# An attention loop reordered around a ring of three score buffers, its causal mask made of smaller pieces

## The chip, the cores and the metric

The kernel runs on one core of one Trainium2 chip. The metric is the device time of one execution in microseconds. The kernel before takes 550.92 us (median of 3 runs, 549.94 to 554.34).

## The reference, cut to what matters

Four batches of 512 tokens with 128 features go through causal attention, a mixture of experts, a gated scan, and the mixture again. Only the attention is touched by the change:

```python
q = (x @ Wq.T).reshape(b, n, H, HD).transpose(0, 2, 1, 3)   # H = 16 heads of HD = 8, n = 512
k = ...; v = ...
q = _rope(q); k = _rope(k)
add_mask = jnp.where(i[:, None] >= i[None, :], 0.0, -10000.0)
scores = jnp.einsum('bhqd,bhkd->bhqk', q, k) * (1 / HD) + add_mask
attn = jax.nn.softmax(scores, axis=-1)
out = jnp.einsum('bhqk,bhkd->bhqd', attn, v)
x = x + out.transpose(0, 2, 1, 3).reshape(b, n, H * HD) @ Wo.T + bo
```

## The kernel before, in words

Attention works in 32 **pairs** of heads, n = 0 to 31, 8 pairs to a batch. The two heads of a pair lie in the upper and lower 64 rows of the tiles q1T and kT (both called heads_arena in the trace): three bfloat16 parts of each of q and k fill slots 0 to 5 of every group of eight rows, slot 6 and slot 7 were unused, except that rows 62 and 63 of each half carry the row maximum. These rows are brought by DMA, issued on the queue of SyncE (SP): `place` (L603) brings the q and k parts of a batch in 12 transfers, `place_max` (L623) brings a pair's maxima in two.

Per pair there are two passes over the causal half of the scores, each in three units:

- `scores(n, u)` (L1344, mask L1349), queries by keys. VectorE (DVE) takes row maxima from them, `row_max` (L1909), unit 0 being tiles 0 and 1 (128 and 256 keys), unit 1 tile 2, unit 2 tile 3. When all three are taken, `split_max` (L1918) cuts the maxima into two bfloat16 words, `turn_max` (L1360, TensorE, PE) transposes them, `copy_max` (L998, ScalarE, ACT) copies them out and `place_max` places them. The passes "S" run two pairs ahead of "T".
- `scores_T(n, u)` (L1375, mask L1380), keys by queries, with the maximum subtracted through rows 62 and 63. ACT takes the exponential, `exps` (L975), and `weigh_values(n)` (L1400) multiplies all of the pair's probabilities with the values. Every two pairs ACT copies the sums, `take_weighed` (L980), PE turns them, `weighed_T` (L1412), and DVE divides, `divide` (L1926, L1927).

All S and T units, and the projections of the next batches ("xn", "q", "k", "v"), share a **ring of three slots** of two PSUM banks each: the k-th unit in the order of `ring_order()` waits until the reader (DVE for S, ACT for T) of unit k - 3 has finished. The order is written out by hand, and each engine runs its own loop over the pairs in matching order; every engine works its instructions strictly in order.

The mask is added by matmuls of a scaled unit matrix with constant rows: per 128-token tile on the diagonal, two halves r by two heads, 128 columns each.

Beside the pairs lies work of other engines: GpSimd (POOL) rotates and splits q and k of batches 1 to 3 (L766 to L780) and, once the scales are known (`set_scales`, DVE, in pair 15, ending at L1979), cuts the expert weights into parts (L824, L827, 16 pieces); ACT makes the high part of a piece (L1030) at the end of pairs 17 to 30. `find_tops` (L1953) on DVE reads the weights in pairs 2 to 12. `pre_queries` (L1004) and `pre_keys` (L1011) on ACT take q and k of batch 2 at the end of pairs 3 and 4. `SLOTS_IN` says after which pair's maxima SP places parts of a batch: of batch 1 after those of pairs 4 and 5. The first unit of batch 1 is S(8, 0).

## Time and profile before

| | |
|---|---|
| median of three runs | 550.92 us |
| the profiled execution | 554.07 us, span 552.1 us |
| attention pairs, T(0,0) to the last weigh_values | 38.66 to 205.17 us of the span |
| busy, PE / DVE / ACT / POOL | 85% / 76% / 61% / 59% of the span |
| granted TensorE clock | 0.947 in the mean, 1.00 from 12 to 230 us |

"Busy" of PE holds the time that its matmuls are in flight; they are pipelined, so the distance from one row's start to the next is what a matmul costs, and its length is what its reader waits for. In a timeline the number in brackets is the engine's idle time ahead of the row, and what ended it. A row "x4" is four instructions in a stretch.

### The profile page before, as it was taken

How to read it: one execution, taken by the hardware profiler on the slowest of the kernel's cores; microseconds unless marked ns; L12 is line 12 of the kernel's file. 1: busy time of each engine (PE TensorE's matmuls, PEld its weight loads, DVE VectorE, ACT ScalarE, POOL GpSimd, SP SyncE). 2: the span in 40 equal slices, each digit the busy share in tenths (PEclk: the TensorE clock that was granted, in tenths of full speed). 3: DMA queues.
4: the chain of work that ended last, by engine and by line, in shares of the span. 5: the costliest groups of instructions: out<-in, count | busy, mean ns of one | idle time of the engine just before them, and what ended most of it. 6: DMA issues, size and time to landing. Idle time of an engine off the chain costs nothing.

```text
span 552.1 us, 14207 instructions
## 1 busy us (share of the span) xinstructions
PE 470.9 (85%) x4943; PEld 312.1 (57%) x4943; DVE 417.3 (76%) x1138; ACT 334.8 (61%) x509; POOL 326.7 (59%) x327
## 2 busy tenths in 40 slices
PE   6889878989999979789899996988999996988930
PEld 2446555656656646335589892334554653987920
DVE  4668689777877769676289992989799772987936
ACT  1337557657788773547199990446665852977920
POOL 5318596007998885877147873663355771657750
PEclk8999999999999999889899999869998998999985
DMA  4746896442531381111479663999000014896826
GB/s 131 164 176 176 221 224 153 115 111 80 156 99 36 106 244 55 45 45 53 144 219 319 211 221 116 227 179 125 11 30 19 31 53 129 242 276 192 264 80 187
DMA packets 88186, 78.16 MB, mean 142 GB/s; under 512 B 9917, under 2 KB 72790, under 8 KB 88118
## 3 DMA queue, kind: packets, MB, share of 16 engines
q1 hardware_dynamic: 76208, 57.81, 41.1%
q10 hardware_dynamic: 7366, 10.07, 6.1%
q0 software_dynamic: 4544, 9.38, 4.9%
q8 instruction: 41, 0.67, 0.5%
q14 instruction: 27, 0.22, 0.1%
HBM read 39.92 MB, written 30.88 MB: 128 GB/s over the span
## 4 chain that ended last, share of the span: by engine, by line
PE 32%; DVE 9%; issue 4%; DMA 3%; ACT 2%; SPq 1%; POOL 1%; POOLq 0%; DVEq 0%; ACTq 0%
PE ps L1647 9%; PE ps L1661 6%; PE ps L1662 3%; PE ps L1521 3%; PE ps L1598 2%; DMA arena<-y_dram 2%; PE ps L1637 1%; SPq L712 1%; PE ps L1723 1%; PE ps L1733 1%; PE ps L1576 1%; DVE x_all L2193 1%; DVE arena L2137 1%; DVE x_all L2189 1%; DMA y_dram<-arena,goes_to 1%
## 5 line engine op out<-in xcount | busy, mean ns | idle before, releaser
L903 POOL DMA_INDIRECT y_dram<-arena,goes_to x78 | 87.5, 1121 | 61.4 <-DVE goes_to L2152 32.6
L1909 DVE TENSOR_REDUCE max_words<-ps 128x2 f32<-128x256 f32 (+3 forms) x128 | 99.0, 819 | 31.9 <-PE ps L1349 31.7
L975 ACT ACTIVATE probs<-ps 128x768 f32<-128x768 f32 (+1 forms) x96 | 80.7, 881 | 30.1 <-PE ps L1380 29.7
L894 POOL DMA_INDIRECT rows_dram<-probs,idx x64 | 66.5, 1039 | 24.8 <-issue 18.4
L1647 PE MATMUL ps<-arena 128*128 128x128 f16 x936 | 65.3, 220 | 6.0 <-issue 5.2
L1188 ACT ACTIVATE arena<-ps,up_back 128x512 f32<-128x512 f32 x78 | 53.5, 687 | 22.9 <-PE ps L1647 22.8
L1661 PE MATMUL ps<-w,probs 128*128 x312 | 60.0, 273 | 4.4 <-DVE probs L2164 3.9
L2164 DVE SCALAR_TENSOR_TENSOR probs<-arena,hid_scale,probs 128x512 f16<-128x512 f32 x78 | 58.6, 751 | 6.0 <-ACT probs L1193 3.8
L1521 PE MATMUL ps<-w,ident_f 128*128 128x512 f16 x184 | 53.7, 416 | 10.6 <-issue 4.0
L1647 PEld LDWEIGHTS ps<-arena 128*128 128x128 f16 x936 | 55.8, 98 | 7.4 <-issue 7.3
L729 POOL TENSOR_TENSOR rstd<-var_eps,minus_half 128x4 f32<-128x4 f32 x16 | 17.5, 1094 | 70.0 <-DVE var_eps L1876 70.0
L1193 ACT ACTIVATE probs<-arena,hid_scale 128x512 f16<-128x512 f32 x78 | 56.3, 722 | 2.6
L1662 PE MATMUL ps<-w,probs 128*128 x312 | 55.7, 219 | 0.0
L1375 PE MATMUL ps<-heads_arena 64*128 64x512 bf16 (+3 forms) x256 | 37.1, 301 | 10.1 <-ACT probs L975 7.0
L1400 PE MATMUL ps<-probs,v_tok 128*32 128x256 f32 (+3 forms) x512 | 41.2, 437 | 4.2 <-ACT probs L975 3.9
L1344 PE MATMUL ps<-heads_arena 62*128 62x128 bf16 (+3 forms) x256 | 35.6, 299 | 4.1 <-DMA heads_arena<-q_words 3.0
L2172 DVE TENSOR_REDUCE arena<-ps 128x128 f32<-128x256 f32 x78 | 32.7, 419 | 8.1 <-PE ps L1662 8.0
L1521 PEld LDWEIGHTS ps<-w,ident_f 128*128 128x128 f16 x184 | 18.0, 105 | 32.9 <-issue 14.0
L1661 PEld LDWEIGHTS ps<-w,probs 128*128 128x128 f16 x312 | 30.5, 98 | 8.8 <-issue 6.0
L1349 PE MATMUL ps<-mask_qk,neg_eye 64*128 64x128 bf16 x512 | 33.7, 215 | 0.0
L1144 ACT ACTIVATE arena<-ps,b,up_back 128x512 f32<-128x512 f32 x32 | 23.1, 772 | 15.5 <-PE ps L1576 7.8
L1380 PE MATMUL ps<-mask_kq,neg_eye 64*128 64x128 bf16 x512 | 31.6, 216 | 0.0
(235 smaller groups left out, 1044.5 us busy)
## 6 DMA issues: line engine op xcount, KB each, us to landing
arena<-weights_dram SPq DMA_DIRECT2D x78, 256.0 KB
rows_dram<-grids SPq DMA_DIRECT2D x64, 260.0 KB, 4.7
heads_arena<-q_words SPq DMA_DIRECT2D x45, 128.0 KB, 2.5
qk_sb<-rows_dram SPq DMA_DIRECT2D x78, 65.0 KB
arena<-in_w ACTq DMA_DIRECT2D x3, 768.0 KB, 9.2
arena<-in_w ACTq DMA_DIRECT2D x9, 256.0 KB, 3.7
weights_dram<-w SPq DMA_DIRECT2D x2, 1152.0 KB, 8.2
w<-in_last_w ACTq DMA_DIRECT2D x8, 256.0 KB, 4.5
```

Of the source, the lines that this page charges most:

```text
L894: nc.gpsimd.indirect_dma_start(rows_dram[r].ap(), bass.IndirectOffsetOnAxis(ap=idx[:, r, b, t, k:k + 1], axis=0), xrow_words_of(r, b)[:, t ...
L903: nc.gpsimd.indirect_dma_start(y_dram.ap(), bass.IndirectOffsetOnAxis(ap=goes_to[:, n % AT_GO:n % AT_GO + 1], axis=0), y_t[:, n % YT, :], ...
L975: nc.scalar.activation(probs[:, n % 2, :, PROB_AT[u]:PROB_AT[u] + size], ps[:, of:of + 2, 0:size], ACT.Exp).then_inc(slot_free[slot_of(("T ...
L1188: nc.scalar.activation(hid_t[:, n % HT, :], ps[:, of, :], ACT.Gelu, scale=up_back[:]).then_inc(bank_free[of], 1)
L1193: nc.scalar.activation(hid16_t[:, n % HT, 0, :], hid_t[:, n % HT, :], ACT.Identity, scale=hid_scale[:]).then_inc(high_t_ready, 1)
L1400: mm = pe.matmul(ps[group:group + OW, PV_BANK, j * P:L], v_flat[:, at_v:at_v + OW], probs[:, n % 2, h, at[j]:at[j] + L - P * j], start=(p ...
L1521: pe.matmul(ps[:, to, :], ident_f16[:], w1[:, 0, 0, :], start=True, stop=True, skip_group_check=True)
L1647: mm = pe.matmul(ps[:, to, c * P:(c + 1) * P], w1t[:, s % WT, w, c * P:(c + 1) * P], xgT[:, n % GT, v, :], start=((w, v) == (0, 0)), stop= ...
L1661: pe.matmul(halves, hid16_t[:, n % HT, 0, c * P:(c + 1) * P], parts, start=(c == 0), stop=False, skip_group_check=True)
L1662: mm = pe.matmul(halves[:, 0, :], hid16_t[:, n % HT, 1, c * P:(c + 1) * P], parts[:, 0, :], start=False, stop=(c == C - 1), skip_group_che ...
L1909: ins = nc.vector.tensor_reduce(max_words[:, n % 2, :, t], ps[:, of:of + 2, o:o + keys], AX.X, ALU.max)
L2164: nc.vector.scalar_tensor_tensor(hid16_t[:, n % HT, 1, :], hid_t[:, n % HT, :], hid_scale[:], hid16_t[:, n % HT, 0, :], ALU.mult, ALU.subt ...
```

## The change

Five things are edited.

- **Order of the ring.** S(n+2, 0) is issued one pair earlier, ahead of T(n-1, 2). S and T units now alternate: S(n+2,1), T(n,0), S(n+2,2), T(n,1), S(n+3,0), T(n,2). `weigh_values(n-1)` stands behind S(n+2,2) instead of ahead of T(n,0).
- **Maxima.** `turn_max(n+2)` stands at the end of pair n on PE (before: `turn_max(n+1)` near its start), `copy_max(n+2)` on ACT between `exps(n,1)` and `exps(n,2)` (before: `copy_max(n+1)` ahead of all), and `weighed_T` at the end of the pair, waiting for that copy.
- **DVE.** `row_max(n+3,0)` is taken in pair n; `divide` and `attention_post` stand behind `find_tops` and the statistics.
- **Mask.** The 64 by 64 block of each diagonal tile that is wholly shut off is now made by the heads' own matmul: slot 6 of q1T and kT holds constant rows, brought by two DMAs of 128 KB per buffer (`half_rows`). The mask matmuls keep two 64 by 64 triangles per tile: 64 columns instead of 128, and units of two tiles take both in one matmul (columns 2 x 64).
- **SP.** `half_rows` precedes the first placings, and again in pair 3; batch 1 is placed after the maxima of pairs 5 and 6 instead of 4 and 5. The arrival of weights is counted in three semaphores instead of nine.

```diff
 PARTS = len(Q_SLOTS)
+HALF_SLOT = 6
+HALF_ROWS_IN = 3
...
-SLOTS_IN = {4: (1, 0, 6), 5: (1, 6, 12), ...}
+SLOTS_IN = {5: (1, 0, 6), 6: (1, 6, 12), ...}
...
+            def half_rows(b):
+                for heads, rows in ((kT, upper_keys_in), (q1T, lower_queries_in)):
+                    sp.dma_start(heads[HALF_SLOT::HD, b], rows.unsqueeze(1).broadcast_to([2 * HD, HP, L])).then_inc(half_rows_in, 16)
             sp.wait_ge(heads_set, 2)
+            half_rows(0)
...
             for n in range(PAIRS):
                 place_max(n)
+                if n == HALF_ROWS_IN:
+                    sp.wait_ge(heads_set, 4)
+                    half_rows(1)
                 if n in SLOTS_IN:
                     place_some(*SLOTS_IN[n])
...
+            copy_max(1)
             for n in range(PAIRS):                    # ACT
-                if n + 1 < PAIRS:
-                    copy_max(n + 1)
+                exps(n, 0)
                 if n >= 2 and n % 2 == 0:
                     take_weighed(n // 2 - 1)
-                exps(n, 0)
                 exps(n, 1)
+                if n + 2 < PAIRS:
+                    copy_max(n + 2)
                 exps(n, 2)
...
+            def mask_diagonals(to, first, tiles, mask):
+                for r in range(2):
+                    for h in range(2):
+                        rows = slice(W2 * h, W2 * h + W2)
+                        of = ps[:, to + h, :].rearrange("p (i c) -> p i c", c=P)[:, first:first + 2 * tiles - 1:2, W2 * r:W2 * (r + 1)]
+                        mm = pe.matmul(of, neg_eye[rows, r, :], mask[rows, r, :].unsqueeze(1).broadcast_to([W2, tiles, W2]),
+                                       start=False, stop=(r == 1), skip_group_check=True)
...
             def weighed_T(g):
-                pe.wait_ge(max_copied, min(2 * g + 4, PAIRS))
+                pe.wait_ge(max_copied, min(2 * g + 5, PAIRS))
...
+            scores(2, 0)
+            turn_max(1)
             for n in range(PAIRS):                    # PE
                 if ahead:
-                    scores(n + 2, 0)
                     scores(n + 2, 1)
-                if n + 1 < PAIRS:
-                    turn_max(n + 1)
-                if n >= 1:
-                    weigh_values(n - 1)
                 scores_T(n, 0)
                 if ahead:
                     scores(n + 2, 2)
+                if n >= 1:
+                    weigh_values(n - 1)
                 scores_T(n, 1)
+                if n + 3 < PAIRS:
+                    scores(n + 3, 0)
+                scores_T(n, 2)
+                if ahead:
+                    turn_max(n + 2)
                 if n >= 2 and n % 2 == 0:
                     weighed_T(n // 2 - 1)
-                scores_T(n, 2)
...
+            row_max(2, 0)
             for n in range(PAIRS):                    # DVE
                 if ahead:
-                    for u in range(3):
-                        row_max(n + 2, u)
+                    row_max(n + 2, 1)
+                    row_max(n + 2, 2)
                     split_max(n + 2)
-                if n >= 2 and n % 2 == 0:
-                    divide(n // 2 - 1)
+                if n + 3 < PAIRS:
+                    row_max(n + 3, 0)
...
+                if n >= 2 and n % 2 == 0:
+                    divide(n // 2 - 1)
```

On TensorE, an even pair before, from the last S unit ahead of it (L1344, L1349) over the turned maxima (L1360) and the weighed values (L1400) to T(n,0) (L1375, L1380) and T(n,1):

```order
L1344 MATMUL ps<-heads_arena 128x384 x2
L1349 MATMUL ps<-mask_qk,neg_eye 128x128 x4
L1360 MATMUL ps<-ident,max_words 16x128
L1400 MATMUL ps<-probs,v_tok 32x512 x2
L1400 MATMUL ps<-probs,v_tok 32x384 x2
L1400 MATMUL ps<-probs,v_tok 32x256 x2
L1400 MATMUL ps<-probs,v_tok 32x128 x2
L1375 MATMUL ps<-heads_arena 128x512 x2
L1380 MATMUL ps<-mask_kq,neg_eye 128x128 x4
L1344 MATMUL ps<-heads_arena 128x512 x2
L1349 MATMUL ps<-mask_qk,neg_eye 128x128 x4
L1375 MATMUL ps<-heads_arena 128x384 x2
```

The same engine now, a whole even pair without its weighed values (which stand between the third and the fourth unit), S units L1374, T units L1402, masks L1358, maxima L1387, `weighed_T` L1435:

```order
L1374 MATMUL ps<-heads_arena 128x384 x2
L1358 MATMUL ps<-mask_qk,neg_eye 128x64 x4
L1402 MATMUL ps<-heads_arena 128x512 x2
...
L1402 MATMUL ps<-heads_arena 128x384 x2
L1358 MATMUL ps<-mask_kq,neg_eye 128x64 x4
L1374 MATMUL ps<-heads_arena 128x128 x2
L1374 MATMUL ps<-heads_arena 128x256 x2
L1358 MATMUL ps<-mask_qk,neg_eye 128x2x64 x4
L1402 MATMUL ps<-heads_arena 128x256 x2
L1402 MATMUL ps<-heads_arena 128x128 x2
L1358 MATMUL ps<-mask_kq,neg_eye 128x2x64 x4
L1387 MATMUL ps<-ident,max_words 16x128
L1435 MATMUL ps<-fold,weighed 128x64 x4
```

The mask matmuls are half as wide, a unit of two tiles has four of them instead of eight, the weighed values moved behind S(n+2,2), and the maxima and `weighed_T` went to the pair's end.

On ScalarE, pair 4 before, from its copy of the maxima (of pair 5) over `take_weighed` and the exponentials to `pre_keys`:

```order
L998 COPY max_rows<-ps 16x128
L980 COPY weighed<-ps 128x512
L975 ACTIVATE probs<-ps 128x2x512
L975 ACTIVATE probs<-ps 128x2x384 x2
L1011 COPY q_words<-ps 128x1024
```

and now, from `pre_queries` of pair 3 on (L1021; L992 is `exps`, L997 `take_weighed`, L1015 `copy_max`, here of pair 6, L1028 `pre_keys`):

```order
L1021 ACTIVATE q_words<-ps 128x1024
L1051 DMA arena<-in_w 128x512
L1054 DMA w<-in_last_w 128x512
L992 ACTIVATE probs<-ps 128x2x512
L997 COPY weighed<-ps 128x512
L992 ACTIVATE probs<-ps 128x2x384
L1015 COPY max_rows<-ps 16x128
L992 ACTIVATE probs<-ps 128x2x384
L1028 COPY q_words<-ps 128x1024
```

The copy stands behind two exponentials and `take_weighed`, and the last exponential behind the copy. On SP, the maxima of pair 4 and what follows, before:

```order
L623 DMA heads_arena<-max_rows 2x4x128 x2
L603 DMA heads_arena<-q_words 16x8x512 x6
L628 DMA rows_dram<-grids 128x4x130
L623 DMA heads_arena<-max_rows 2x4x128 x2
L603 DMA heads_arena<-q_words 16x8x512 x6
```

and now, from the maxima of pair 3 on:

```order
L637 DMA heads_arena<-max_rows 2x4x128 x2
L616 DMA heads_arena<-in_upper_keys 16x8x512
L616 DMA heads_arena<-in_lower_queries 16x8x512
L642 DMA rows_dram<-grids 128x4x130 x2
L637 DMA heads_arena<-max_rows 2x4x128 x2
L642 DMA rows_dram<-grids 128x4x130 x2
L637 DMA heads_arena<-max_rows 2x4x128 x2
L612 DMA heads_arena<-q_words 16x8x512 x6
L642 DMA rows_dram<-grids 128x4x130
L637 DMA heads_arena<-max_rows 2x4x128 x2
L612 DMA heads_arena<-q_words 16x8x512 x6
```

The second half of batch 1's placings now stands behind the maxima of pair 6, which ACT copies in pair 4.

## Rows read from the trace of the kernel before

**Rows 1.** Waits of 30 to 190 us: who waited for whom, us, times, longest.

```profile
ACT probs L975 <- PE ps L1380: 27.4, 32, 2.3
DVE max_words L1909 <- PE ps L1349: 25.7, 38, 1.7
```

**Rows 2.** Timeline of PE, pairs 23 and 24: start, length, instruction, idle before.

```profile
163.22 0.39 PE L1375 MATMUL ps<-heads_arena 64*128 64x512 bf16 x2
164.84 0.28 PE L1375 MATMUL ps<-heads_arena 64*128 64x256 bf16 x2 [0.51 <-ACT probs L975]
...
168.56 1.10 PE L1412 MATMUL ps<-fold,weighed 128*128 128x64 f32 x8
...
171.16 1.29 PE L1400 MATMUL ps<-probs,v_tok 128*32 128x512 f32 x16 [0.17 <-ACT probs L975]
172.38 0.39 PE L1375 MATMUL ps<-heads_arena 64*128 64x512 bf16 x2
...
172.72 0.38 PE L1344 MATMUL ps<-heads_arena 62*128 62x512 bf16 x2
```

**Rows 3.** Timeline of PE, four bfloat16 matmuls of 32 to 8 columns.

```profile
217.94 0.24 PE L1567 MATMUL ps<-sel,counts 128*128 128x32 bf16 x4
```

**Rows 4.** Timeline of ACT, pair 24.

```profile
167.67 0.59 ACT L980 COPY weighed<-ps 128x512 f32<-128x512 f32 x1 [0.61 <-PE ps L1400]
168.16 1.73 ACT L975 ACTIVATE probs<-ps 128x1024 f32<-128x1024 f32 x2
170.21 0.81 ACT L975 ACTIVATE probs<-ps 128x768 f32<-128x768 f32 x1 [0.32 <-PE ps L1380]
...
171.58 0.24 ACT L998 COPY max_rows<-ps 16x128 bf16<-16x128 bf16 x1
```

**Rows 5.** Timeline of DVE, the row maxima of pair 27.

```profile
170.60 1.89 DVE L1909 TENSOR_REDUCE max_words<-ps 128x2 f32<-128x256 f32 x3 [0.18 <-PE ps L1349]
173.25 1.23 DVE L1909 TENSOR_REDUCE max_words<-ps 128x2 f32<-128x1024 f32 x1 [0.76 <-PE ps L1349]
```

**Rows 6.** `split_max` by its source line: durations in ns, shortest, median, longest.

```profile
L1918 DVE TENSOR_TENSOR max_words<-max_words x32: 170/172/792, 30.3 to 194.2; 128x8 bf16<-128x8 f32 x32
```

**Rows 7.** Timeline of ACT at the end of pair 3.

```profile
59.76 1.02 ACT L1004 ACTIVATE q_words<-ps 128x1024 f32<-128x1024 f32 x1 [2.82 <-POOL q_words L780]
```

**Rows 8.** Timeline of SP's DMA issues, pairs 4 and 5.

```profile
61.00 1.15 SPq L623 DMA_DIRECT2D heads_arena<-max_rows  x2
62.25 4.55 SPq L603 DMA_DIRECT2D heads_arena<-q_words  x6
```

**Rows 9.** Timeline of PE: S(8,0) and T(6,0).

```profile
70.94 0.23 PE L1344 MATMUL ps<-heads_arena 62*128 62x128 bf16 x2 [1.42 <-DMA heads_arena<-q_words]
...
73.93 0.39 PE L1375 MATMUL ps<-heads_arena 64*128 64x512 bf16 x2 [0.91 <-DMA heads_arena<-max_rows]
```

**Rows 10.** Timeline of POOL: its first work behind the scales, and behind the last piece.

```profile
127.64 1.28 POOL L748 TENSOR_TENSOR x_all<-x_all,bo 128x512 f32<-128x512 f32 x1 [8.72 <-DVE down_back L1979]
...
203.79 3.08 POOL L729 TENSOR_TENSOR rstd<-var_eps,minus_half 128x4 f32<-128x4 f32 x3
```

**Rows 11.** Waits of 127 to 206 us.

```profile
POOL arena L824 <- ACT w L1030: 4.6, 5, 1.4
```

**Rows 12.** Timeline of PE, T(15,0) and T(30,0).

```profile
124.43 0.39 PE L1375 MATMUL ps<-heads_arena 64*128 64x512 bf16 x2
...
196.27 0.39 PE L1375 MATMUL ps<-heads_arena 64*128 64x512 bf16 x2
```

**Rows 13.** Timeline of DVE behind the pairs: the division in pair 30, the next normalization.

```profile
198.26 0.26 DVE L1926 RECIPROCAL rec<-ps 128x16 f32<-128x16 f32 x1 [3.63 <-PE ps L1412]
...
204.88 4.44 DVE L1882 TENSOR_SCALAR heads_arena<-x_all,mean,rstd 128x128 f32<-128x128 f32 x12
```

**Rows 14.** Timeline of PE and a window (PE, PEld, DVE, ACT, POOL busy, PEclk): a long wait.

```profile
344.04 6.33 PE L1521 MATMUL ps<-w,ident_f 128*128 128x512 f16 x15 [3.13 <-DMA arena<-y_dram]
...
343.20:349.90 6.70, 5.87 (x14) 2.11 (x15) 5.53 (x25) 0.40 (x2) 1.73 (x3) 0.50 0.96 278
```

## What was predicted

> **What bounds the kernel now.** I read the page first, then the waits of the attention stretch, then timelines of two plain pairs on PE, ACT and DVE, then what POOL and SP do beside them. In the waits, ACT stands 27.4 us for T units and DVE 25.7 us for S units [rows 1], in a stretch in which the page has PE busy nine tenths: no engine is full, each waits in turn. In pairs 23 and 24 the rhythm of two plain pairs (one has `weighed_T`) shows: T(23,0) at 163.22, T(25,0) at 172.38, so **9.16 us for two** [rows 2]. In them PE idles 0.51 ahead of a T unit because the exponential of T(n,0) isn't done (the ring is three deep), and 0.17 ahead of the weighed values. While PE works off two S units in a row and then 1.2 us of weighed values (171.16 to 172.38), ACT has no T unit.
>
> **The mask.** A T unit of 512 columns with its mask takes 172.72 - 172.38 = 0.34 [rows 2]; 512 columns at 2.4 GHz are 0.21, so a tile's four mask matmuls of 128 columns, two heads side by side, cost 0.12. With 64 columns each they would cost 0.06 if the step follows the columns. The trace bounds it from below [rows 3]: four matmuls of 32 to 8 columns lie in 0.24, most of it the last one's own length, so the three steps between them are 0.08 at most, under 0.03 each; the other end is no gain, a step as now. I take 0.06: it lies between, and the columns have governed every step so far. A unit of two tiles then takes 0.11 for its masks instead of 0.23, a unit of one 0.06 instead of 0.12: per pair 2 x (0.12 + 0.06 + 0.06) = 0.45 of PE, 14 us over 32 pairs. Most of it is off the path, as the next part shows. The strided outputs of the two-tile masks have no row. The Trainium skill (PSUM — Partial Sum Buffer, Specifications) says that any non-contiguous access pattern slows matmuls significantly; by it these units would gain nothing and the sum would be some 1.5 us longer, and no trace here shows it.
>
> **The new order in two plain pairs.** I laid it out: unit by unit, each at the later of its engine's turn and its release. Durations: S and T units 0.22 to 0.28 on PE; weighed values 1.22, `weighed_T` 1.04 [rows 2]; unit's end to reader's start 0.20 (a matmul is in flight that long behind its issue: the lengths of 0.28 in [rows 2] against steps of 0.12 and less), reader's end to the next unit 0.06, an estimate from the same timelines; exponentials 1.03 and 0.81, the next one starting some 0.1 before the end, `take_weighed` 0.59 likewise, copy 0.24 [rows 4]; row maxima 0.98 for unit 0, 0.95, 1.23 [rows 5]; split 0.17 [rows 6]. From S(n+2,1) of an odd pair:
>
> - DVE ends the division late, since `weighed_T` now stands at the end of the even pair: row maxima of unit 1 from 0.57, of unit 2 from 1.43 to 2.66.
> - Split to 2.96, turn 3.02, copy 3.28 to 3.52; ACT's third exponential stands **behind the copy**: 3.38 to 4.19.
> - Even pair: T(n,0) at 3.96, S(n+2,2), which needs the slot of that exponential, at 4.25; weighed values 4.53 to 5.75; `take_weighed` 5.90, second exponential 6.38, copy 7.09 to 7.33; `weighed_T`, behind the copy, 7.39 to 8.43. Then the odd pair begins again.
>
> So **8.43 for two pairs, against 9.16**: 0.73 won, no more, because the path runs in a circle through DVE, PE, ACT and PE again, and PE idles about 0.8 ahead of `weighed_T`. The masks lie in it with 0.1 to 0.2. The split took up to 0.79 [rows 6]; from pair 17 on, where POOL is busy, it takes 0.2 longer in the mean of its rows, and once in two pairs it is on the path: 0.53 won there.
>
> **Batch 1 comes late.** ACT reaches `pre_queries` of batch 2 at the end of pair 3 and waits 2.82 for POOL, to 59.76 [rows 7]. That time is set by POOL's chain, not by the pairs, so whatever the first pairs win is lost here; and POOL's start waits for statistics that now stand behind one more row maximum, some 0.8 later: 60.5. Before, the copy of pair 5's maxima followed at once, SP issued them at 61.00 and batch 1's second placings from 62.25 to 66.80 [rows 8], and S(8,0) began at 70.94 after a wait of 1.42 for them [rows 9]. Now SP needs the copy of pair **6**, which stands in pair 4 behind `pre_queries` (0.95), the exponential (0.92), the weighed values that `take_weighed` waits for, and the second exponential: 64.5 by the same bookkeeping, 3.8 later, and S(8,0) at 74.7. PE would be ready at 70.9 by the bookkeeping (pair 4's projection and `weighed_T` come first). T(6,0) then comes 1.55 behind S(8,0), not 2.99, since the weighed values no longer stand between: 76.25 against 73.93, **+2.3**. Bounds: none of it, if landing is quicker with the part that is placed early, and +4.
>
> **Pairs 6 to 14** hold 4.5 double pairs: 4.5 x 0.73 = 3.3 won, and 0.8 more since statistics and projections fall into DVE's and PE's new pauses: T(15,0), before at 124.43 [rows 12], comes 2.3 - 4.1 = **-1.8**. **Pairs 15 to 29**: 7.5 x 0.53 = 4.0, T(30,0), before at 196.27, at **-5.8**. **The end**: in pair 30 `weighed_T` moves behind the T units, so the division comes about 3.7 behind T(30,0) instead of 1.99 (198.26 - 196.27), and the norms and the applying at 204.88 hang on it [rows 13]: +1.7. Sum: **-4.1**.
>
> **POOL as a floor.** From the scales (127.64) to its next norm (203.79) POOL has 76.2 us with 4.6 of waits for ACT [rows 10, 11], so 71.5 of work that nothing here shortens, and the norm at 204.88 follows it by 0.1. `set_scales` now stands behind one more row maximum, 1.4 later in its pair: scales at -1.8 + 1.4 = -0.4, POOL's end at best -5.0. The -4.1 just fits under it; more than another microsecond can't be had in the late pairs.
>
> **The rest costs nothing**: `half_rows(0)` is issued when SP would wait for the first q parts; the second two issues (1.2 us) in pair 3 stand ahead of nothing but fills and maxima placed two pairs early; fewer semaphores change no wait. If the cover of the maxima went, T units would wait as the 0.91 in rows 9; that wait I expect gone. The copy's slot in PSUM, the sums' slot and the order of `divide` add waits that are already in the bookkeeping.
>
> **Sum.** The profiled execution is 554.07, so 549.97; the median of the runs shown is 3.15 lower: 550.92 - 4.1 = **546.8**.
>
> **Rivals.**
>
> - *The circle is looser than my bookkeeping and early batches land sooner* (25%). For it: 51 us of waits [rows 1] and 0.8 of spare PE per double pair. Against: the copy ahead of the third exponential. S(8,0) without delay gives T(15,0) at -4.1 or a little better, scales at -3, POOL's floor at -7.6 to -8: **542.5**.
> - *The long early wait lets PE's clock fall* (13%). PE would stand 3.8 us at S(8,0). A wait of 3.13 ended at 344.04, and the granted clock over 343.2 to 349.9 was 0.50 [rows 14], the lower level, 1.2 GHz; a wait of 1.42 at 70.94 was followed by 1.00. Work of two pairs on PE, 6.7 us of units, would take up to twice as long in part: +3.5, **550.3**. The Trainium skill (TensorE: Matmul & The Clock Gate, Why this matters for your kernels) says that PE should have no idle gaps over about 3 us between bursts, or the clock returns to half; the rows at 344 agree.
> - *Nothing won* (8%): the cycle is 8.86, then the gain of 11 cycles (3.3) pays the 2.3 and the 1.7 less what pairs 6 to 14 add: **551**.
> - *Slower* (12%): the path through split, turn, copy and third exponential, which was off the path before, has become the clock of the loop. It decides from a double pair of 8.86 us on. If the split is as long as its longest, 0.79 [rows 6], in both pairs (+1.24), or the copy waits behind more of ACT's weight pieces, the cycle is 9.5: 11 x 0.34 = 3.7 + 1.6 + 1.7 = +7.0, **558**. For it speaks that POOL is busy nine tenths from 140 us on and the split is long just then; against it that in an even pair the split has 0.5 to spare.
>
> **Numbers.** My forecast has 42%, with a range of its own of 544 to 550. A measurement of this kernel tells about 1% from no change, 5.5 us: faster is below 545.4, slower above 556.4. Below 545.4 lie the first rival and a quarter of my own case: 0.35. Above 556.4 the last: 0.12. The rest, 0.53, is within 1%. The range 540.5 to 554 leaves out the last rival and a tail of the first.
>
> **What would show it.** Right: two plain pairs 8.4 to 8.7 us apart on PE; idle of some 0.8 ahead of `weighed_T`, ended by ACT's copy; mask steps of 0.06 for a one-tile unit; a wait of 3 to 4 us at S(8,0) for batch 1's DMA; POOL's waits for ACT under 1 us in sum; T(30,0) near 190.5. Wrong: S(8,0) without a wait (then 542 to 544), a granted clock of 0.5 near 75 us, or third exponentials that end later than 4.2 us into the odd pair. Everything behind 205 us should keep its durations; if it moves by more than 1 us against its own start, the difference is not the attention's.

## The result, and the profile after

The change is slower: **559.79 us** (median of 4 runs, 556.99 to 564.44; a fourth run of the kernel before makes its median 552.51), 1.0111 times the kernel before (95% interval 1.0058 to 1.0165): a small loss, but clear of the noise. The forecast was 546.8, the range 540.5 to 554. The profiled execution took 559.59, span 557.7, which is 5.5 more than the span before. Some executions of every kernel here come out slower; the ratios leave these out, the medians in us do not, and the profiles of e5, e6 and e8 are of such executions.

Where the time goes, in starts of T(n,0) and of the applying behind the pairs (timelines of PE and DVE, us of the span):

| | before | after | difference | forecast |
|---|---|---|---|---|
| T(0,0) | 38.7 | 39.7 | +1.0 | 0 |
| T(6,0) | 73.9 | 76.5 | +2.6 | +2.3 |
| T(8,0) | 83.1 | 86.8 | +3.7 | |
| T(15,0) | 124.4 | 129.4 | +4.9 | -1.8 |
| T(30,0) | 196.3 | 199.7 | +3.4 | -5.8 |
| the applying | 204.9 | 210.7 | +5.8 | -4.1 |
| applying to the end of the span | 347.3 | 347.0 | -0.2 | 0 |

What stands behind the attention kept its length in these two profiles, so the whole difference between them is made ahead of 210.7. (Over all profiles that stretch is between 344.3 and 353.4 long, so for the others the applying says more than the span.) Two plain pairs in the timeline of PE after (it answers to [rows 2]; S units L1374, T units L1402, masks L1358, maxima L1387, `weighed_T` L1435):

```profile
169.12 0.38 PE L1402 MATMUL ps<-heads_arena 64*128 64x512 bf16 x2
...
171.15 0.22 PE L1358 MATMUL ps<-mask_kq,neg_eye 64*128 64x64 bf16 x4
171.21 0.33 PE L1374 MATMUL ps<-heads_arena 62*128 62x128 bf16 x4
...
175.28 0.28 PE L1358 MATMUL ps<-mask_qk,neg_eye 64*128 64x128 bf16 x4
175.40 0.33 PE L1402 MATMUL ps<-heads_arena 64*128 64x256 bf16 x4
...
176.55 1.08 PE L1435 MATMUL ps<-fold,weighed 128*128 128x64 f32 x8 [0.56 <-issue]
...
177.80 0.38 PE L1402 MATMUL ps<-heads_arena 64*128 64x512 bf16 x2
```

T(23,0) to T(25,0) is 8.68 against 9.16. A one-tile mask takes 0.06 (171.15 to 171.21), a two-tile mask with its strided output 0.12 (175.28 to 175.40). PE idles 0.56 ahead of `weighed_T`. The row only says "issue", but ACT's timeline has the copy of the maxima, for which `weighed_T` waits, ending at 176.46:

```profile
175.51 0.82 ACT L992 ACTIVATE probs<-ps 128x768 f32<-128x768 f32 x1
176.22 0.24 ACT L1015 COPY max_rows<-ps 16x128 bf16<-16x128 bf16 x1
176.36 0.79 ACT L992 ACTIVATE probs<-ps 128x768 f32<-128x768 f32 x1
```

The early pairs, in the timeline of PE after: S(6,2) in pair 4, S(8,0), and T(6,0) (they answer to [rows 9]); then SP's second placings [rows 8] and ACT's `pre_queries` [rows 7]:

```profile
62.69 0.39 PE L1374 MATMUL ps<-heads_arena 62*128 62x512 bf16 x2 [1.80 <-ACT q_words L1021]
...
74.95 0.34 PE L1374 MATMUL ps<-heads_arena 62*128 62x128 bf16 x4 [3.05 <-issue]
...
76.52 0.61 PE L1402 MATMUL ps<-heads_arena 64*128 64x512 bf16 x2
```
```profile
67.12 3.83 SPq L612 DMA_DIRECT2D heads_arena<-q_words  x6
```
```profile
61.61 1.02 ACT L1021 ACTIVATE q_words<-ps 128x1024 f32<-128x1024 f32 x1 [2.24 <-POOL q_words L797]
```

S(8,0) begins at 74.95 (forecast 74.7) behind a wait of 3.05. Windows of the same trace (length, busy PE, PEld, DVE, ACT, POOL with their counts, PEclk, DMA share, GB/s) show the clock at 1.2 GHz right behind it, and once more near 28 us:

```profile
27.90:34.80 6.90, 5.93 (x28) 2.24 (x26) 3.07 (x6) 1.86 (x3) 1.51 (x2) 0.51 0.78 287
...
75.80:79.20 3.40, 3.25 (x29) 1.54 (x32) 3.40 (x6) 1.98 (x3) 3.26 (x4) 0.50 0.48 122
```

The end, in the timelines of DVE and POOL and the waits from 128 to 212 us (they answer to [rows 10, 11, 13]):

```profile
204.07 0.26 DVE L1952 RECIPROCAL rec<-ps 128x16 f32<-128x16 f32 x1 [4.56 <-PE ps L1435]
...
210.58 0.16 DVE L1902 SCALAR_TENSOR_TENSOR var_eps<-sq_sum,mean_dif 128x4 f32<-128x4 f32 x1
210.66 3.54 DVE L1908 TENSOR_SCALAR heads_arena<-x_all,mean,rstd 128x128 f32<-128x128 f32 x8
```
```profile
134.44 1.28 POOL L765 TENSOR_TENSOR x_all<-x_all,bo 128x512 f32<-128x512 f32 x1 [8.85 <-DVE down_back L2005]
...
208.47 2.06 POOL L746 TENSOR_TENSOR rstd<-var_eps,minus_half 128x4 f32<-128x4 f32 x2
210.82 1.04 POOL L746 TENSOR_TENSOR rstd<-var_eps,minus_half 128x4 f32<-128x4 f32 x1 [0.29 <-DVE var_eps L1902]
```
```profile
POOL arena L841 <- ACT w L1047: 2.7, 4, 0.9
```

POOL begins behind the scales at 134.44 instead of 127.64 [rows 10] and is done 74.0 later (76.2 before, with 2.7 of waits instead of 4.6). Two floors lie close together at the applying: POOL's norms, 1.03 each from 208.47 on, of which the first would be done at 209.5, and DVE's own statistics, which follow the division of 204.07 without a pause and end at 210.74. DVE's come last: POOL waits 0.29 for them ahead of its third norm.

### The profile page after: what moved, and what is told of

Read it like the earlier page. It is cut to its first block, busy times and chain, and to the rows that moved or that the text cites. A ratio compares the mean times of both kernels' runs of the same rounds, so it can differ in the third digit from the quotient of the medians.

```text
span 557.7 us, 13696 instructions
## 1 busy us (share of the span) xinstructions
PE 463.2 (83%) x4685; PEld 300.8 (54%) x4687; DVE 419.2 (75%) x1138; ACT 334.0 (60%) x509; POOL 325.0 (58%) x327
## 4 chain that ended last, share of the span: by engine, by line
PE 31%; DVE 9%; issue 5%; DMA 3%; ACT 2%; SPq 1%; POOL 1%; POOLq 0%; DVEq 0%; ACTq 0%
PE ps L1673 9%; PE ps L1687 6%; PE ps L1688 3%; PE ps L1547 3%; PE ps L1624 2%; DMA arena<-y_dram 2%; PE ps L1663 1%; SPq L729 1%; PE ps L1759 1%; PE ps L1602 1%; DVE arena L2166 1%; DVE x_all L2222 1%; DMA y_dram<-arena,goes_to 1%; PE ps L1637 1%; PE ps L1749 1%
## 5 line engine op out<-in xcount | busy, mean ns | idle before, releaser
L992 ACT ACTIVATE probs<-ps 128x768 f32<-128x768 f32 (+1 forms) x96 | 83.7, 875 | 27.8 <-PE ps L1358 27.3
L911 POOL DMA_INDIRECT rows_dram<-probs,idx x64 | 65.2, 1018 | 24.8 <-issue 18.1
L1374 PE MATMUL ps<-heads_arena 62*128 62x128 bf16 (+3 forms) x256 | 34.5, 309 | 12.1 <-issue 3.1
L1402 PE MATMUL ps<-heads_arena 64*128 64x512 bf16 (+3 forms) x256 | 33.5, 302 | 5.6 <-DVE max_words L1935 5.2
L1547 PEld LDWEIGHTS ps<-w,ident_f 128*128 128x128 f16 x184 | 17.2, 104 | 34.0 <-issue 11.8
L1687 PEld LDWEIGHTS ps<-w,probs 128*128 128x128 f16 x312 | 30.5, 98 | 8.8 <-issue 6.1
L1688 PEld LDWEIGHTS ps<-w,probs 128*128 128x128 f16 x312 | 30.5, 98 | 0.0
L1423 PEld LDWEIGHTS ps<-probs,v_tok 128*32 128x32 f32 x512 | 19.5, 110 | 17.2 <-issue 7.1
```

Of the source, the lines that this page charges most:

```text
L911: nc.gpsimd.indirect_dma_start(rows_dram[r].ap(), bass.IndirectOffsetOnAxis(ap=idx[:, r, b, t, k:k + 1], axis=0), xrow_words_of(r, b)[:, t ...
L992: nc.scalar.activation(probs[:, n % 2, :, PROB_AT[u]:PROB_AT[u] + size], ps[:, of:of + 2, 0:size], ACT.Exp).then_inc(slot_free[slot_of(("T ...
L1423: mm = pe.matmul(ps[group:group + OW, PV_BANK, j * P:L], v_flat[:, at_v:at_v + OW], probs[:, n % 2, h, at[j]:at[j] + L - P * j], start=(p ...
L1547: pe.matmul(ps[:, to, :], ident_f16[:], w1[:, 0, 0, :], start=True, stop=True, skip_group_check=True)
L1687: pe.matmul(halves, hid16_t[:, n % HT, 0, c * P:(c + 1) * P], parts, start=(c == 0), stop=False, skip_group_check=True)
L1688: mm = pe.matmul(halves[:, 0, :], hid16_t[:, n % HT, 1, c * P:(c + 1) * P], parts[:, 0, :], start=False, stop=(c == C - 1), skip_group_che ...
```

## The experiments

Each ran on a chip beside the kernel before, whose medians there were 554.2 (e1 to e4), 553.3 (e5 to e8), 554.0 (e9 to e12) and 553.5 us (e13 to e15), 17 runs each. Lengths are between starts of T(n,0) in the profiled execution; "scales" is the start of DVE's last instruction for them.

| kernel | T(8,0) | 8 to 15 | 15 to 30 | scales | applying | ratio to before, 95% |
|---|---|---|---|---|---|---|
| before | 83.1 | 41.3 | 71.8 | 127.4 | 204.9 | 1 |
| after | 86.8 | 42.6 | 70.3 | 134.2 | 210.7 | 1.0111, 1.0058 to 1.0165 |
| e1 masks alone | 84.3 | 40.2 | 68.5 | 127.3 | 202.4 | 0.9956, 0.9916 to 0.9995 |
| e2 order alone | 86.6 | 43.4 | 72.6 | 134.8 | 213.5 | 1.0197, 1.0148 to 1.0245 |
| e3 placed early | 84.3 | 43.3 | 70.9 | 132.4 | 209.4 | 1.0165, 1.0103 to 1.0227 |
| e4 sums early | 89.8 | 43.0 | 72.5 | 137.1 | 216.8 | 1.0305, 1.0250 to 1.0359 |
| e5 ring alone | 86.6 | 44.6 | 79.7 | 134.9 | 220.3 | 1.0274, 1.0218 to 1.0331 |
| e6 values first | 91.4 | 46.3 | 93.3 | 141.5 | 240.9 | 1.0616, 1.0556 to 1.0677 |
| e7 copy last | 90.5 | 46.5 | 77.0 | 143.1 | 225.2 | 1.0344, 1.0289 to 1.0398 |
| e8 masks awake | 82.1 | 40.1 | 68.6 | 125.0 | 200.2 | 0.9928, 0.9884 to 0.9972 |
| e9 values behind | 82.7 | 46.0 | 73.2 | 132.4 | 213.0 | 1.0145, 1.0094 to 1.0195 |
| e10 maxima two ahead | 89.5 | 48.9 | 89.2 | 141.7 | 237.3 | 1.0675, 1.0607 to 1.0744 |
| e11 maxima one ahead | 83.0 | 41.5 | 69.3 | 128.7 | 205.2 | 1.0062, 1.0019 to 1.0105 |
| e12 after awake | 86.3 | 42.6 | 69.8 | 133.7 | 209.7 | 1.0120, 1.0065 to 1.0175 |
| e13 sums next pair | 87.1 | 41.7 | 68.9 | 132.9 | 208.6 | 1.0080, 1.0044 to 1.0117 |
| e14 masks, values split | 82.8 | 43.2 | 75.4 | 128.8 | 211.0 | 1.0118, 1.0063 to 1.0173 |
| e15 end early | 86.5 | 42.6 | 69.8 | 133.9 | 210.3 | 1.0149, 1.0087 to 1.0212 |

**e1 and e2: the two halves of the change.** e1 is the change with the order of before (the diff of the order undone, narrow masks and constant rows kept); e2 is the kernel before with the new order.

> The kernel before with the narrow masks and constant rows alone, in the old order of all loops. Theory (the masks do nothing for the end, the order costs): PE gets about 0.45 us a pair back, but in the old order PE is what the plain pair is made of (8.47 of 9.16 us of two pairs), so here the saving should show: two plain pairs near 8.4 to 8.7 us, T(30,0) some 8 us earlier than in the kernel before, capped by GpSimd's work behind the scales; ratio 0.985 to 0.99. Rival (a step of 64 columns or the strided output isn't cheaper in truth, or the constant rows cost something at the start): ratio 0.998 to 1.01.

> The kernel before with the new order of all loops alone, masks as they were (128 columns, no constant rows). Theory (the order is what made it slower): 0.45 us a pair more on PE than in the changed kernel, part of it on the path; ratio to before 1.012 to 1.025. Rival (the constant rows and masks made it slower, the order gains): ratio below 1.0.

e1: 551.59 us. The masks alone win, if barely clear of 1 and by less than either number of the theory: they take the plain pairs T(23,0) to T(25,0) from 9.16 to 8.77, and T(30,0) comes 3.3 earlier, not 8. Its timeline of PE has the wait for the exponential ahead of T(23,2) as before, a little longer (0.62 against 0.51):

```profile
161.53 0.39 PE L1398 MATMUL ps<-heads_arena 64*128 64x512 bf16 x2
...
163.10 0.34 PE L1398 MATMUL ps<-heads_arena 64*128 64x256 bf16 x4 [0.62 <-ACT probs L989]
...
170.30 0.39 PE L1398 MATMUL ps<-heads_arena 64*128 64x512 bf16 x2
```

e2: 564.6 us. The order alone loses 2%, as the theory has it, and its T(23,0) to T(25,0) is 9.13, hardly better than the 9.16 before. Its loss and the masks' win add up to about the change (1.0197 - 0.0044 = 1.015, against 1.011).

**e3: batch 1 placed as before.**

```diff
-SLOTS_IN = {5: (1, 0, 6), 6: (1, 6, 12), ...}
+SLOTS_IN = {4: (1, 0, 6), 5: (1, 6, 12), ...}
```

> The changed kernel with batch 1 placed after the maxima of pairs 4 and 5, as before, instead of 5 and 6. Theory (3.05 us of wait at S(8,0) and the half clock of 3.4 us behind it are about 4 us of the loss): the wait goes to under 0.5 us, no clock of 0.5 near 75 us, T(8,0) 3 to 4 us earlier than 86.8; the end 3 to 4 us earlier than the changed kernel, ratio to before 1.003 to 1.006. Rival (the wait only takes the place of waits that come later, or the landing is bound by the transfers' traffic and not by the time of issue): T(15,0) as in the changed kernel, 129.4, ratio 1.009 to 1.013.

S(8,0) no longer waits and T(6,0) is at 73.1, T(8,0) at 84.3; but 8 to 15 takes 43.3 (the clock is at 0.5 from 78.5 and from 95.6, 3.4 each), and T(30,0) comes only 1.3 earlier. 561.1 us: the late placing is real, but removing it did not make the kernel faster. Part of why lies in the clock: from T(8,0) to T(15,0) PE needs 36.9 outside of its waits with the second low window in it, 35.2 in the change without one. What the placing is worth at an equal clock stays open.

**e4: `weighed_T` and the division where they were.** In pair n, `weighed_T` ahead of T(n,2) and the turned maxima, the division ahead of `row_max(n+3,0)`.

> The changed kernel with weighed_T ahead of T(n,2) and of the turned maxima, and with divide ahead of row_max(n+3,0) on VectorE: weighed_T no longer waits for the copy of the maxima. Theory (PE's idle 0.56 ahead of weighed_T in each even pair is on the path, and in pair 30 the division ends late): two plain pairs 8.2 to 8.4 us instead of 8.68, the division in pair 30 about 1 us sooner, ratio to the changed kernel 0.992 to 0.995. Rival (the turned maxima now wait for the division, and ScalarE's third exponential with them): two plain pairs 8.7 or more, ratio to the changed kernel 1.0 or more.

570.3 us, worse: PE waits 2.7 for the division ahead of the maxima and 1.2 for the weighed copy from T(15,0) to T(30,0). Of its 6.2 us behind the change at the applying, 3.0 are there at T(8,0) already: S(8,0) waited 4.30, and the clock was at 0.5 for 6.8 us from 76.1 on. The change's own place is the better one in its order.

**e5, e6, e7: one piece of the new order undone at a time.** e5 keeps the alternating ring alone; e6 and e7 are the change with:

```diff
                 if ahead:
                     scores(n + 2, 1)
+                if n >= 1:
+                    weigh_values(n - 1)
                 scores_T(n, 0)
                 if ahead:
                     scores(n + 2, 2)
-                if n >= 1:
-                    weigh_values(n - 1)
```
```diff
                 exps(n, 1)
-                if n + 2 < PAIRS:
-                    copy_max(n + 2)
                 exps(n, 2)
+                if n + 2 < PAIRS:
+                    copy_max(n + 2)
```

> Masks and constant rows as in the change, S and T units alternating with S(n+3,0) one pair earlier and its row maximum behind the split, but the maxima turned and copied one pair ahead as before, the weighed values ahead of T(n,0), weighed_T ahead of T(n,2), the division ahead of the tops, batch 1 placed after pairs 4 and 5. Theory A (the loss of pairs 6 to 14 comes from moving the weighed values and the maxima's copy, not from the alternating ring): T(8,0) to T(15,0) under 41.0 us (41.34 before, 42.59 in the change), T(30,0) about 192, time 548 to 552 against 554 before. Theory B (the early S(n+3,0) itself is the loss: DVE takes one more row maximum ahead of the statistics, the scales and the norms): scales at 130 or later, T(8,0) to T(15,0) at 42 or more, time 556 to 561.

> The change with one edit: weigh_values(n-1) stands ahead of T(n,0) again instead of behind S(n+2,2). Theory A (behind S(n+2,2) the weighed values no longer cover PE's wait for ACT's copy of a projection): the waits of S(n+2,2) for ACT's q_words in pairs 4 to 14 fall from 0.5 to 1.8 us to under 0.3, T(8,0) to T(15,0) comes to about 41.3 us (42.59 in the change), time 3 us under the change, about 557. Theory B (the order of the weighed values is no cause; ACT gets its T units later when 1.2 us of weighed values stand ahead of them): T(8,0) to T(15,0) stays at 42.5 or more, plain double pairs lengthen from 8.7 to 9.2 us, time 2 to 4 us over the change, about 564.

> The change with one edit: the copy of the turned maxima of pair n+2 stands on ACT behind the third exponential instead of ahead of it. Theory A (the circle of the prediction: split, turn, copy, third exponential sets the cycle when POOL lengthens the split): T(15,0) to T(30,0) falls from 70.35 to 66 to 68 us, time 3 us under the change, about 558. Theory B (the copy costs no more than its own 0.24 us and the late weighed_T, which waits for it, is what costs): weighed_T waits 0.8 longer each second pair, T(15,0) to T(30,0) 70.5 to 73, time the same as the change or 2 us over it, 561 to 563.

570.9, 590.8 and 574.2 us: the first theory of all three falls, and the losses exceed the rivals' numbers too. From T(15,0) to T(30,0) PE waits 14.9 for probabilities in e5 and 12.9 in e6, against 0.4 in the change: with the ring alternating, every S unit takes the slot of a T unit and waits for its exponential, and 1.2 us of values in front of T(n,0) is more than three slots cover. These waits are not the whole of e6's loss. Its window from T(15,0) to T(30,0):

```profile
137.70:230.90 93.20, 74.61 (x933) 43.59 (x929) 54.93 (x96) 55.24 (x86) 64.47 (x71) 0.88 0.28 77
```

The clock is at 0.5 for 22.8 us in it, and PE's time outside of its waits is 75.4 against 62.8 in the change, so more than half of the 22.9 us that the stretch grew by is PE's own work and not its waits. In e7, PE's waits over the same pairs:

```profile
PE ps L1435 <- issue: 7.9, 7, 1.3
```

The copy ahead of the third exponential was the lesser evil; `weighed_T` waits for it either way, 3.5 in the change and 7.9 here. Of the 6.7 us that T(15,0) to T(30,0) grew by, PE's waits in sum are 2.7; the other 3.9 are PE's time outside of them, with the clock at 0.5 for 11.1 us of the stretch.

**e8: the clock at the start.** e1 with fillers:

```diff
                 scores(0, u)
+            warm_up(2)
             pre_tokens(1)
             scores(1, 0)
+            warm_up(3)
             turn_max(0)
```

> The masks of 64 columns and constant rows alone, in the order of before, with five filler products of TensorE added at the start of attention: two behind S(0,*), three ahead of the first turned maxima. Theory A (every kernel with the narrow masks shows a granted clock of 0.50 for 6.8 us from 27 to 28 us, since PE stands longer idle ahead of the first maxima; the fillers keep it up): no low window at 27 to 34 us, T(0,0) at 38.6 instead of 39.4, T(30,0) 0.8 to 1 us under the 193.0 of masks alone, time 1 us under it. Theory B (the low clock there has another cause, or what it costs is lost again at the wait for POOL before pair 4): T(4,0) not earlier than 61.3, time the same as masks alone, 551 to 552.

Windows of e1 and of e8:

```profile
27.30:34.10 6.80, 6.12 (x25) 2.42 (x26) 2.97 (x6) 1.50 (x3) 1.79 (x2) 0.50 0.83 308
```
```profile
27.30:34.10 6.80, 5.70 (x34) 2.71 (x36) 5.03 (x7) 1.86 (x3) 1.99 (x2) 1.00 0.86 320
```

T(0,0) is at 37.8 instead of 39.4, T(30,0) at 190.8 instead of 193.0: theory A. The gain in the time, 0.9928 against 0.9956, is inside both intervals; the single profile lost it again behind 208 us, where its clock was at 0.5 for 13.7 us. This is the **fastest version**, ahead of both kernels by its interval. It takes 548.70 us beside 553.23 in the runs that the ratio compares (552.69 beside 553.26 in all).

**e9 and e10: one piece of the new order put into the old ring** (both with the narrow masks): the weighed values behind S(n+2,2) in e9; the maxima turned and copied two pairs ahead, with `weighed_T` and the division at the pair's end, in e10.

> Narrow masks in the old ring (S(n+2,0) and S(n+2,1) together, T(n,1) and T(n,2) together), maxima one pair ahead as before, and one thing of the new order: weigh_values(n-1) behind S(n+2,2), take_weighed behind the first exponential. Theory A (moving the weighed values is the loss): T(8,0) to T(15,0) 42 us or more against 40.2 with masks alone, T(15,0) to T(30,0) over 70, time 558 to 563. Theory B (the loss needs the alternating ring or the early maxima; values that stand behind S(n+2,2) give ACT its T unit earlier): T(15,0) to T(30,0) 66 to 68.5, the 5.5 us of PE's waits for probabilities nearly gone, time 548 to 551.

> Narrow masks in the old ring, weighed values ahead of T(n,0) as before, and one thing of the new order: maxima turned and copied two pairs ahead, the copy between the second and the third exponential, weighed_T and the division at the end of the pair. Theory A (the circle split, turn, copy, third exponential and weighed_T's wait for the copy are the loss): waits of 0.4 to 1.3 us ahead of weighed_T in every even pair, T(15,0) to T(30,0) 70 to 74 against 68.5 with masks alone, time 556 to 562. Theory B (the maxima two pairs ahead cost nothing in a ring that has two S units early): T(15,0) to T(30,0) 68 to 69, time 550 to 552.

562.4 and 591.5 us: theory A of e9, and more than theory A of e10 allowed. In e9, ACT gets the weighed copy late, so `weighed_T` waits 3.6 from T(15,0) to T(30,0); in e10 PE waits 6.8 for splits and 11.4 for probabilities, and the clock is at 0.5 for 11.8 us of that stretch. Neither piece pays by itself; with e5 this says that the pieces cost less together than alone.

**e11: the change without its maxima part.** Maxima one pair ahead, `weighed_T` ahead of T(n,2), batch 1 placed after pairs 4 and 5; ring and values as in the change.

> The change without its maxima part: ring alternating, weighed values behind S(n+2,2), row maximum of S(n+3,0) early, but maxima turned and copied one pair ahead, weighed_T ahead of T(n,2), batch 1 placed after pairs 4 and 5. Theory A (the maxima part is what costs the change its gain): T(15,0) to T(30,0) 66 to 68.5, no wait ahead of weighed_T, scales near 128, time 548 to 552. Theory B (the alternating ring costs by itself: each S unit stands alone behind a T unit, DVE and ACT in turn hold its slot): T(15,0) to T(30,0) 70 to 73, time 559 to 563, no better than the change.

557.3 us, 1.0062, between the numbers of the two theories: T(8,0) 3.8 earlier than in the change, 1.1 less in each of the two next stretches, scales 5.5 earlier. At the applying that is 5.4 of the 8.2 us between the change and masks alone; in the times it is 0.5% of 1.5%, with intervals that overlap. So the maxima part, with its late placing of batch 1, is a large piece of the loss. But 15 to 30 is still 0.8 above masks alone, and 8 to 15 is 1.3 above.

**e12: the change kept awake.** The fillers of e8, and twelve products of 512 columns into the ring's slot while PE waits at S(8,0).

> The change with filler products of TensorE and nothing else: two behind S(0,*), three ahead of the first turned maxima, twelve while PE waits for batch 1 ahead of S(8,0). They do no work of the kernel. Theory A (the granted clock of 0.50 at 28.0 and at 75.8 costs 1.0 and 2.2 us, and only that): no low window at 28 and 76, T(0,0) 38.2, T(8,0) at about 83.5 instead of 86.8, what stands behind it keeps its lengths, time 3 us under the change, 556 to 557. Theory B (the clock is not what T(6,0) to T(8,0) loses: the wait for batch 1 leaves ACT and DVE empty and they fill again slowly): S(8,0) at 74.5 to 75 and T(8,0) at 86 or later with the clock at 1.00, time the same as the change.

PE's timeline of e12 at S(8,0), and the windows ahead of and behind the fall:

```profile
70.06 2.75 PE L1367 MATMUL ps<-heads_arena 62*128 62x512 bf16 x12
74.02 0.34 PE L1378 MATMUL ps<-heads_arena 62*128 62x128 bf16 x4 [1.21 <-DMA heads_arena<-q_words]
...
76.44 2.36 PE L1427 MATMUL ps<-probs,v_tok 128*32 128x512 f32 x16
```
```profile
72.70:76.10 3.40, 1.83 (x32) 1.16 (x33) 1.59 (x3) 0.97 (x3) 3.26 (x4) 1.00 0.16 36
76.10:79.50 3.40, 3.40 (x34) 1.64 (x32) 3.06 (x5) 1.63 (x3) 3.25 (x4) 0.51 0.99 294
```

The low window at 28 us is gone and T(4,0) is 1.7 earlier (58.8), but S(8,0) only 0.9, since it waits for batch 1's transfers; the clock falls at 76.1 all the same. Of the 1.7, 1.0 is left at the applying, and the time, 561.2 us, doesn't show it (in its profile the clock is at 0.5 for 17.1 us from 216 us on). What that fall costs by itself stays open, since the fillers did not prevent it.

**e13: no wait for the copy.** `weighed_T` moved from the end of the even pair to behind S(n+3,1) of the next, its division between the two row maxima there.

```diff
                     scores(n + 2, 1)
+                if n >= 3 and n % 2 == 1:
+                    weighed_T(n // 2 - 1)
...
-                if n >= 2 and n % 2 == 0:
-                    weighed_T(n // 2 - 1)
```

> The change with weighed_T moved from the end of the even pair to behind S(n+3,1) of the odd pair, its division to between the two row maxima of that pair. Theory A (PE's wait ahead of weighed_T for the copy, 3.5 us from pair 15 to 29 and 1.8 from 8 to 14, is the price of the maxima part): that wait gone, T(15,0) to T(30,0) 67 us against 70.35, time 4 us under the change, about 556. Theory B (the wait only stands where PE would wait anyway, for the third exponential or a row maximum; and the division now stands ahead of the third row maximum): PE's waits for DVE grow from 2.6 to 5 or more, T(15,0) to T(30,0) 70 to 72, time 559 to 562.

The wait is gone, here from T(23,0) to T(25,0) in its timeline of PE, 8.49 apart:

```profile
167.92 0.39 PE L1402 MATMUL ps<-heads_arena 64*128 64x512 bf16 x2
...
175.04 0.34 PE L1374 MATMUL ps<-heads_arena 62*128 62x384 bf16 x2 [0.40 <-ACT probs L992]
...
175.37 1.10 PE L1435 MATMUL ps<-fold,weighed 128*128 128x64 f32 x8
176.41 0.39 PE L1402 MATMUL ps<-heads_arena 64*128 64x512 bf16 x2
```

15 to 30 takes 1.4 less, 8 to 15 0.9 less; 557.7 us, 1.0080. So 2.3 of the 5.3 us of that wait were price, the rest came back as waits for probabilities (3.1 instead of 0.4, from T(15,0) to T(30,0)): between the two theories. The longer waits for DVE that B expected did not come (1.5 instead of 2.6).

**e14: the values in two halves, in the old ring** (on e8).

```diff
-                    weigh_values(n - 1)
+                    weigh_values(n - 1, (0, 1))
                 scores_T(n, 0)
                 if ahead:
                     scores(n + 2, 2)
+                if n >= 1:
+                    weigh_values(n - 1, (2, 3))
```

> Narrow masks, fillers at the start, the old ring and the old maxima, and the weighed values of a pair in two halves: eight products ahead of T(n,0), eight behind S(n+2,2), the copy of the weighed values on ACT behind the first exponential. Theory A (T(n,0) comes 0.6 earlier, so ACT starves less and PE's waits for probabilities, 5.5 us from pair 15 to 29, shrink to 2): T(15,0) to T(30,0) 65 to 66.5 against 68.6 with masks and fillers, time 4 us under them, near 547. Theory B (as with the whole of the values behind S(n+2,2), a later copy of the weighed values makes weighed_T wait, and T(n,1) comes later by what T(n,0) wins): waits for the weighed copy of 2 to 4 us, T(15,0) to T(30,0) 69 to 72, time 552 to 558.

559.4 us. PE's waits for probabilities did fall, from 5.5 to 2.3, and those for the weighed copy rose to 3.7, as rival B says. But 15 to 30 grew by 6.7 with waits that were the same in sum (6.5 against 6.7), more than B's 72. Most of it is the products themselves, in its timeline of PE:

```profile
155.95 1.05 PE L1419 MATMUL ps<-probs,v_tok 128*32 128x512 f32 x8 [0.34 <-ACT probs L989]
156.94 0.39 PE L1398 MATMUL ps<-heads_arena 64*128 64x512 bf16 x2
...
157.60 0.63 PE L1419 MATMUL ps<-probs,v_tok 128*32 128x256 f32 x8
158.16 0.34 PE L1398 MATMUL ps<-heads_arena 64*128 64x384 bf16 x2
```

Eight and eight take 0.99 + 0.56 = 1.55, the sixteen together 1.22 [rows 2] (the trace counts two for each product of the kernel). Over 15 pairs that is 5.0 of the 6.9 that PE's time outside of waits grew by; the other 1.9 isn't worked out.

**e15: `weighed_T` of pair 30 ahead of T(30,2), nowhere else.**

> The change with one edit in one pair: weighed_T of pair 30 ahead of T(30,2). Theory A (the late division is what puts the applying 11.0 us behind T(30,0) instead of 8.6): division at T(30,0) + 2.6, applying at T(30,0) + 9.2, 1.5 to 2 us won there, time 558. Theory B (the applying waits for POOL, whose work follows the scales, and not for the division): applying still 10.5 to 11 behind T(30,0), time the same as the change, 559 to 561.

Division 4.35 behind T(30,0) (4.36 in the change), applying 11.3 behind it (10.95); 561.1 us. Nothing was won, and neither theory is tested by it, since the division did not move: `weighed_T` could not start, because it waits for ACT's weighed copy, which follows the weighed values, and these stand behind T(30,0) and wait 0.67 for probabilities. The other kernels tell the two places apart. The division comes 1.99 behind T(30,0) with both as before (masks alone, e5), 3.25 with `weighed_T` alone at the pair's end (e10), 3.99 and 4.48 with the values alone behind S(n+2,2) (e11, e9). So the place of the values makes the end late, and once it has, that of `weighed_T` adds only 0.4.

## Why the prediction was wrong

It said -4.1 us for the profiled execution, and +5.8 was measured at the applying: 9.9 off. By its own steps:

- **Masks: right in the step, wrong in worth.** The steps of 0.06 and 0.12 are as forecast. The sentence "most of it is off the path" failed. In e1 the masks alone took 0.39 from two plain pairs and 3.3 from pairs 15 to 29, where PE's time outside of waits (the length less the waits in its timeline) fell from 66.7 to 62.1 and its waits rose only from 5.2 to 6.4. That is 0.30 a pair, where 0.45 was forecast (and 2 x (0.12 + 0.06 + 0.06) is 0.48); pauses under 0.15 are not listed as waits and are part of the 62.1.
- **The plain cycle: right, credited to the wrong edit.** Forecast 8.43, or 8.63 with the long split; measured 8.68, with the forecast wait ahead of `weighed_T` (0.56, forecast 0.8). But masks in the old order give 8.77. I laid out by hand only the new order with the new masks, never the old order with them, so I missed that 0.39 of the measured 0.48 come without any reordering. The order's own worth in the best pairs is 0.09.
- **Pairs 6 to 14: the step that failed, -4.1 forecast, +2.3 measured** (T(6,0) to T(15,0): 52.8 against 50.5). I multiplied the plain cycle's gain by 4.5 and added 0.8 because projections and statistics would fall into pauses. There are hardly plain pairs in that stretch. T(8,0) to T(15,0) is 1.1 shorter with masks alone and 1.3 longer in the change, so the order costs 2.4. All of it is waiting: PE's time outside of its waits is 35.15 in both, its waits are 7.4 in the change and 5.1 with masks alone. PE's waits from T(8,0) to T(15,0), the six longest of the change, then those of masks alone (there S units are L1370, T units L1398, values L1419, `weighed_T` L1431):

```profile
PE ps L1402 <- DVE max_words L1935: 2.4, 6, 0.6
PE ps L1435 <- issue: 1.8, 4, 0.6
PE ps L1374 <- ACT probs L992: 0.9, 2, 0.7
PE ps L1387 <- DVE max_words L1944: 0.9, 1, 0.9
PE ps L1374 <- ACT q_words L1021: 0.5, 1, 0.5
PE ps L1374 <- ACT q_words L1028: 0.5, 1, 0.5
```
```profile
PE ps L1398 <- DVE max_words L1928: 1.4, 4, 0.4
PE ps L1370 <- DVE max_words L1928: 1.3, 3, 0.7
PE ps L1398 <- ACT probs L989: 0.9, 2, 0.6
PE ps L1419 <- ACT probs L989: 0.7, 2, 0.3
PE ps L1439 <- DVE max_words L1928: 0.5, 1, 0.5
PE ps L1431 <- ACT weighed L994: 0.4, 1, 0.4
```

  `weighed_T` waits 1.4 more, PE waits 1.0 for ACT's copies of projections and 0.9 for a split ahead of the turned maxima, where masks alone have none of either; the waits for row maxima and probabilities are 1.1 less. The forecast had the first in its cycle and the other two, for these pairs, at nothing. By the runs, the maxima part holds 1.1 of the 2.4 (e11), of which the wait for the copy is 0.9 (e13). The rest goes with ring and values. The waits for projections follow the place of the values: e9, which has them behind S(n+2,2) in the old ring, shows 0.7 of them in these pairs, masks alone and e6, with the values ahead of T(n,0), none (in pair 4 of the change such a wait is 1.80, at 62.69). What they cost by themselves no run isolates: e6 lost far more elsewhere.
- **Batch 1 late: right, with luck in the number.** S(8,0) at 74.95 and T(6,0) +2.6 against 74.7 and +2.3. Two misses cancel: SP began the second placings 4.9 later than before (67.12 against 62.25, [rows 8]), not 3.8, since `pre_queries` began 1.85 later and not 0.8; and S(8,0) followed them by 7.8 instead of 8.7. Of the change's late T(8,0), 2.5 (e3) hang on the placing.
- **The clock rival was half right.** The clock fell behind the wait of 3.05, and T(6,0) to T(8,0) took 10.3 instead of 9.2 in e11, the same ring with other maxima and without the low clock: about 1 of the 3.5 that I gave it. The Trainium skill (TensorE: Matmul & The Clock Gate, Why this matters for your kernels) names idle gaps of some 3 us as what lets the clock return to half. The fall in the change fits that, the one in e12 behind a wait of 1.21 does not. The low clock near 28 us, in no term of mine, costs 1.7 at T(0,0) by e8, and is why the change's T(0,0) is 1.0 late (38.0 in e12, without it) though its S(0,0) is 0.7 early. It is in 11 of the 12 profiles of kernels with narrow masks and no fillers, in none with wide masks or fillers, and not in e9, though e9 gives PE the same work as masks alone up to T(0,0): one profile of a kernel does not settle what its clock does there.
- **Pairs 15 to 29: -4.0 forecast, -1.5 measured.** Masks alone give -3.3, so the order takes 1.8 back. I had one value for all double pairs. Masks alone do have one, 8.77 for those from 19, 20, 21, 22 and 23; in the change the same take 9.0, 9.2, 9.5, 9.0 and 8.7. The 8.68 that agrees with my cycle is the best of them and not the rule.
- **The end: +1.7 forecast, +2.3 measured**, right in size; its reason, the place of `weighed_T`, is the smaller part (+1.3 in e10), and the place of the values, which the forecast did not count here, the larger (+2.0 in e11; see e15).
- **POOL's floor: right as a mechanism, at a wrong time.** It runs from the scales: in the change POOL is done 74.0 behind its start. Scales at -0.4 were forecast, +6.8 measured, of which T(15,0) is 4.9 and the later place in the pair 1.9 (1.4 forecast). By that floor at most 1.2 us more of gain in pairs 15 to 29 could have reached the end (209.5 against 210.66).
- **The slower rival** was named for the split in the circle. It has part of the cause: the 32 splits take 12.8 us in sum, 11.1 before, and PE waits 0.9 for one of them in pairs 8 to 14 and 1.1 for four in pairs 15 to 29, against none and 0.3 with masks alone. But its sign, double pairs of 9.5 throughout, did not come, and the waits for projections were in no rival. That the reordered loop would come out slower stood at 12%.
- **Slips in the sums**, none of which moves the forecast: the waits of [rows 1] are 53.1 in sum, not 51; a floor of -7.6 to -8 gives 542.9 to 543.3 for the first rival, not 542.5; 8.43 + 1.24 is 9.67, not 9.5.
- **The strided masks.** Four products of 2 x 64 columns take 0.12, as the four of 128 contiguous columns did before (0.34 less 0.22, [rows 2]). The Trainium skill (PSUM — Partial Sum Buffer, Specifications) expected a slowdown; these runs show none.

What stays open: what of the order's remaining loss in pairs 8 to 14 (1.3 us) belongs to the projections' copies, what makes the clock fall at 76.1 in e12, and why it falls near 28 us in e1 and not in e9.

## What to carry to other kernels

When a change has two parts, lay out each by itself on the old schedule, with the same bookkeeping: here the cheap masks carried all of the gain, and the reordering that surrounded them lost it. A loop that is laid out for its plain iteration says little of the iterations that carry other work; count how many are plain before multiplying. A tight order of three engines around three slots is hard to better by moving one piece: of eleven variants of the new order and the old (e3 to e7, e9 to e11, e13 to e15), none beat the old order with the new masks. And when a variant waits more, look at the granted clock before pricing the waits: in e6 and e7 PE's time outside of its waits grew by more than the waits did.

## What the runs showed of the hardware

- The weighed products, which write four groups of 32 rows, run beside each other. An estimate: a product of 512 float32 columns costs 0.48 in the projections of before (four from 30.64 to 32.55 in PE's timeline), so the sixteen with their 5120 columns would take 4.8 us one behind the other; they take 1.22. Cut into eight and eight they take 1.55 (e14), and at the same price that is about the longest group of each part: 2 x 512, then 2 x 256 columns, 1.43, against 2 x 640, 1.19, for the sixteen. No run tests another cut.
- The granted clock fell to 0.5 behind a wait of only 1.21 that 2.75 us of products had preceded (e12), while a wait of 1.42 before [rows 9] was followed by 1.00. The length of the last wait alone does not decide, and in e1 and e9 the same work of PE was followed by 0.50 in the one and by 1.00 in the other near 28 us.
- A strided output of 2 x 64 columns in PSUM costs a matmul nothing (0.12 for four, either way).
- `split_max`, 0.17 alone, took up to 1.22 in the change, at 95.47, while POOL worked on its own from 94.18 to 99.12.
